# A DLRM tower with a two-layer CIN on one core: half of the packing copies move from VectorE to ScalarE

### Which function is being tuned?

```python
e  = stack([tbl_f[ids[:, f]] for f in range(26)], axis=1)         # 2048 x 26 x 32
x1 = einsum('bik,bjk,hij->bhk', e, e, W1) + b1[None, :, None]      # H = 128
x2 = einsum('bik,bjk,hij->bhk', x1, e, W2) + b2[None, :, None]     # H = 128
z  = sum(concatenate([x1, x2], axis=1), axis=-1)                   # 2048 x 256
h  = relu(concatenate([z, dense_ctx], axis=1) @ W_top1 + b_top1)   # 272 -> 512
h  = relu(h @ W_top2 + b_top2)                                     # 512 -> 256
y  = h @ W_top3
```

### Which lines change?

`pack` is split. A helper `pieces` holds the five copies of one half of the fields. VectorE now copies the second half (c = 1) and, after a semaphore, does the copies within `tsum` as before. ScalarE copies the first half (c = 0) and the four copies of the cross moments (`CROSS`), in a new `pack_half`; it stands behind `fill_diag` and ahead of `z_move` in ScalarE's step, and in the first tile ahead of `fill_diag`. The waits for a free `packs` and a complete `tsum` are made on both engines.

```diff
+        def pieces(copy, into, n, c):
+            first, second = 32 * 2 * c, 32 * (2 * c + 1)
+            own_at, other_at = c * TS + c * HF, c * TS + (1 - c) * HF
+            upper = slice(LOW, LOW + UPPER)
+            quadrant, slot = ONE_UPPER[c]
+            copy(into[first:first + UPPER, P28:P28 + N28, :], tsum[upper, n, other_at:other_at + N28, :])
+            copy(into[second:second + UPPER, P28 + NU_LAST, :], tsum[upper, n, other_at + N28, :])
+            copy(into[second:second + tri(SMALL), P28 + MU_SMALL:P28 + MU_SMALL + SMALL, :],
+                 tsum[0:tri(SMALL), n, own_at:own_at + SMALL, :])
+            copy(into[second:second + UPPER, P28 + MU_TALL:P28 + MU_TALL + HF - TALL, :],
+                 tsum[upper, n, own_at + TALL:own_at + HF, :])
+            return copy(into[32 * quadrant:32 * quadrant + UPPER, P1 + slot, :], tsum[upper, n, c * TS + ONE, :])
...
             def pack(t, n):
...
                 eng.wait_ge(t_out, UNITS * t + UNITS)
-                for c in range(2):
...
-                for j, (lo, hi) in enumerate(CROSS):
...
-                last.then_inc(pieces_out, 1)
+                pieces(nc.vector.tensor_copy, into, n, 1)
                 eng.wait_ge(pieces_out, t + 1)
...
+            def pack_half(t, n):
+                into = packs
+                if isinstance(t, int) and t == TILES - 1:
+                    into = last_packs
+                    eng.wait_ge(last_packs_zero, 1)
+                elif isinstance(t, int) and t < 1:
+                    eng.wait_ge(packs_zero, 1)
+                else:
+                    eng.wait_ge(z_full, t)
+                eng.wait_ge(t_out, UNITS * t + UNITS)
+                pieces(nc.scalar.copy, into, n, 0)
+                for j, (lo, hi) in enumerate(CROSS):
+                    last = nc.scalar.copy(into[32 * j:32 * j + HF, P1:P1 + hi - lo, :],
+                                          tsum[FIELD0:ROWS, n, HF + lo:HF + hi, :])
+                last.then_inc(pieces_out, 1)
...
                 if known and t == 0:
                     v_out(AFTER_V1, PREPS)
+                if known and t == 0:
+                    pack_half(t, n)
                 if not known or t < TILES - 1:
                     for half in range(2):
                         fill_diag(t + 1, 1 - n, half)
                 if known and t == TILES - 1:
                     h1_move(t - 2, i - 1, 1)
+                    pack_half(t, n)
+                if not known or 0 < t < TILES - 1:
+                    pack_half(t, n)
                 if not known or t >= 1:
                     z_move(t - 1, i - 1 + n, 1 - n)
```

More of the change, by code:

```diff
@@ L267, in build @@
         pieces_out, packs_ready = sem("pieces_out"), sem("packs_ready")
+        packs_zero = sem("packs_zero")
         last_packs_zero = sem("last_packs_zero")
@@ L564, in _ @@
             eng.wait_ge(top2_ready, 1)
-            nc.vector.memset(packs[:, :, :], 0.0).then_inc(dve_own, 1)
-            own += 1
-            eng.wait_ge(dve_own, own)
+            nc.vector.memset(packs[:, :, :], 0.0).then_inc(packs_zero, 1)
             def pack(t, n):
@@ L574, in pack @@
                     eng.wait_ge(last_packs_zero, 1)
-                elif not (isinstance(t, int) and t < 1):
+                elif isinstance(t, int) and t < 1:
+                    eng.wait_ge(packs_zero, 1)
+                else:
                     eng.wait_ge(z_full, t)
                 eng.wait_ge(t_out, UNITS * t + UNITS)
-                for c in range(2):
[L579 to L592, removed]
-                for j, (lo, hi) in enumerate(CROSS):
-                    last = nc.vector.tensor_copy(into[32 * j:32 * j + HF, P1:P1 + hi - lo, :],
-                                                 tsum[FIELD0:ROWS, n, HF + lo:HF + hi, :])
-                last.then_inc(pieces_out, 1)
+                pieces(nc.vector.tensor_copy, into, n, 1)
                 eng.wait_ge(pieces_out, t + 1)
```

### What does the profiler show before the change?

How to read it: one execution, slowest core, us unless ns; L and a number is a source line. 1 busy time by engine, 2 the same in 40 slices (tenths; PEclk the granted TensorE clock), 3 DMA queues, 4 the chain that set the end, 5 groups by cost and what they waited for, 6 DMA issues and landing times.

```text
span 564.8 us, 13710 instructions
## 1 busy us (share of the span) xinstructions
PE 506.6 (90%) x5314; PEld 491.9 (87%) x5314; DVE 452.1 (80%) x1253; ACT 254.6 (45%) x528; POOL 358.5 (63%) x275
## 2 busy tenths in 40 slices
PE   4859498977889998999997989999899999999997
PEld 4638498977889998999897989999899989999987
DVE  6654966939896979789897869798979898998652
ACT  7635463535434545354434345354445453555501
POOL 5663275764764887768786868777777877780100
PEclk9888699997979998999998999999999999999999
DMA  6510020201020202011110202020202020000000
GB/s 201 170 65 8 5 56 10 55 10 54 12 56 10 53 13 53 11 38 26 32 31 16 47 10 52 10 52 12 52 9 54 10 53 9 10 9 4 1 1 2
DMA packets 14050, 19.58 MB, mean 35 GB/s; under 512 B 5171, under 2 KB 11576, under 8 KB 13886
## 3 DMA queue, kind: packets, MB, share of 16 engines
q1 hardware_dynamic: 5502, 14.73, 7.2%
q0 software_dynamic: 8512, 4.38, 6.9%
HBM read 19.08 MB, written 0.01 MB: 34 GB/s over the span
## 4 chain that ended last, share of the span: by engine, by line
PE 85%; DVE 6%; issue 4%; ACT 2%; another core or an unknown queue 1%; DMA 1%; SPq 0%; DVEq 0%; ACTq 0%; POOLq 0%
PE psum L884 35%; PE psum L906 20%; PE psum L925 11%; PE psum L970 4%; PE psum L948 4%; PE psum L900 3%; DVE work L651 3%; PE psum L837 2%; PE psum L858 2%; PE psum L860 2%; DVE onehot L477 1%; ACT t_area L754 1%; PE psum L943 1%; PE psum L830 1%
## 5 line engine op out<-in xcount | busy, mean ns | idle before, releaser
L388 POOL DMA_INDIRECT emb<-in_tbl,idx x266 | 355.6, 1337 | 151.6 <-issue 64.7
L884 PE MATMUL psum<-diag,work 128*109 128x108 f32 x2048 | 214.0, 262 | 19.0 <-issue 10.2
L884 PEld LDWEIGHTS psum<-diag,work 128*109 128x109 f32 x2048 | 205.1, 178 | 22.6 <-issue 12.1
L754 ACT COPY t_area<-psum 109x432 f32<-109x432 f32 x256 | 128.5, 520 | 166.8 <-PE psum L884 144.2
L651 DVE TENSOR_TENSOR work<-embT 128x32 f32<-128x32 f32 (+12 forms) x416 | 129.1, 384 | 0.0
L906 PE MATMUL psum<-t_area,v 128*128 128x128 f32 x608 | 74.8, 281 | 5.3 <-issue 5.3
L906 PEld LDWEIGHTS psum<-t_area,v 128*128 128x128 f32 x608 | 72.1, 197 | 6.7 <-issue 6.7
L738 ACT COPY diag<-embT 32x416 f32<-32x416 f32 x128 | 69.9, 546 | 11.7 <-DVE embT L633 10.1
L925 PE MATMUL psum<-table_parts,onehot 125*128 125x96 bf16 x1350 | 62.7, 206 | 2.7 <-ACT v L725 1.7
L925 PEld LDWEIGHTS psum<-table_parts,onehot 125*128 125x128 bf16 x1350 | 60.5, 98 | 3.5 <-issue 2.6
L633 DVE STREAM_TRANSPOSE embT<-emb 128x416 f32<-128x416 f32 x32 | 30.8, 974 | 34.1 <-DMA emb<-in_tbl,idx 31.5
(11 more groups left out here) (103 smaller groups left out, 465.2 us busy)
## 6 DMA issues: line engine op xcount, KB each, us to landing
ids_all<-in_short_ids SPq DMA_DIRECT2D x15, 625.0 KB
emb<-in_tbl,idx POOLq DMA_INDIRECT x266
t_area<-in_L_rec_W SPq DMA_DIRECT2D x1, 1664.0 KB
work<-in_W_top SPq DMA_DIRECT2D x2, 512.0 KB
onehot<-in_tbl SPq DMA_DIRECT2D x5, 156.2 KB
onehot<-in_tbl SPq DMA_DIRECT2D x5, 125.0 KB
t_area<-in_L_rec_W SPq DMA_DIRECT2D x1, 338.0 KB, 2.8
idx<-in_ids SPq DMA_DIRECT2D x4, 52.0 KB, 1.8
```

Of the source, the lines that this page charges most:

```text
L388: eng.indirect_dma_start(emb[n][:, f * K:(f + 1) * K], None, tables[f], bass.IndirectOffsetOnAxis(ap=idx[:, t * F + f:t * F + f + 1], axis=0),
L754: nc.scalar.copy(dst, src).then_inc(t_out, 1)
L884: last = nc.tensor.matmul(dst[:, :, c * TS:(c + 1) * TS], pairs[:, half, g % HALF, c, :], diag[:, g, :, :], start=True, stop=True)
```

### What were the times without the change?

| quantity | value |
|---|---|
| median of three runs | 566.0 us (560.35 to 566.7) |
| profiled execution, own time | 566.63 us |
| its span | 564.8 us |
| PE busy | 506.6 us (90%) |
| DVE busy | 452.1 us (80%) |
| ACT busy | 254.6 us (45%) |
| POOL busy | 358.5 us (63%) |
| PE share of the chain that ended last | 85% |
| mean granted TensorE clock | 0.964 |

### What was expected?

TensorE was taken to bound the kernel from tile to tile; stalls of 32 us in 12 steps, 4.7 us in the last tile and 2 us in the first made about 39 us, or 605 us, taken as 600 us, range 586 to 610 us.

### Faster or slower?

Change in run time: +7.9%.

The changed kernel took 615.1 us (median of ten, 603.8 to 619.8) beside 564.2 us (558.8 to 570.4) for the kernel before in the same comparison. The ratio is 1.079 with a 95% interval of 1.070 to 1.088, which is some 44 us. The profiled execution took 606.3 us; its span is 604.4 us, 39.6 us longer than the span before.

What follows compares the result with a forecast made beforehand.

Steps and rivals of the forecast that it cites:

- VectorE's packing is off the path: In a middle step VectorE's packing ends long before `cin` reads it, so taking copies from VectorE gives little there.
- Nine copies of about 5.7 us: ScalarE's nine moved copies, at about 0.20 us plus 0.83 ns a column, come to about 5.7 us.
- The bank is free 7.0 us after `cin`: Unit 0's bank comes 7.0 us after `cin`, wanted at 4.34 us: TensorE stalls about 2.7 us in 12 steps, 32 us.
- The later waits absorb part of it: Later waits inside a step may absorb part of the loss, so 600 us was taken instead of 605 us.
- The last step: The last tile has no lookup between its units, so TensorE would stall about 4.7 us there.
- The first tile: In the first tile ScalarE packs after its weight copies and VectorE must wait for it, perhaps 2 us.
- The way to no loss: ScalarE's nine copies under about 3 us: no bank late, time about 558 us; no chance of its own given.

### Why the change made the kernel slower, and where the prediction stood

The main cause: ScalarE's nine copies wait for the end of `cin`, and so begin just when TensorE starts the next tile's units, whose PSUM banks only ScalarE empties. TensorE then waits for the first bank, 2.38 to 3.31 us in each of the twelve middle steps and 4.50 us in the last, and in half of the middle steps its clock falls to half around that wait. Ten copies that nobody reads, 5.2 us in all, made the kernel before 3.4% slower (2.6 to 4.2%) at the same place, with its packing untouched, and 0.4% slower (0.0 to 0.8%) in ScalarE's idle time ahead of the end of `cin`. Lengthened to the 5.7 us of the change they cost 6.2% (5.2 to 7.3%) at that place, on another chip. The whole change cost 7.9% (7.0 to 8.8%).

- **VectorE's packing is off the path, so relieving it gives little: held.** With VectorE made to repeat ScalarE's copies the kernel was 9.0% over the one before (8.3 to 9.7%), beside 7.9% (7.0 to 8.8%) for the change: a per cent or so may be VectorE's gain.
- **Nine copies of about 5.7 us: held.** They took 5.64 us (358.96 to 364.60).
- **The bank is free 7.0 us after `cin`, 4.34 us is when it is wanted, so 2.7 us of wait in each of 12 steps, 32 us: held.** Unit 0's copy ended 6.75 us after `cin`, and the wait was 2.46 us in that step; the twelve waits add up to 31.0 us. In the Trainium skill, "Perfetto Trace Analysis", section "Optimization Strategy", the same gap repeating on the engine that should be saturated can mean too little PSUM for the next tile. The gap repeats here too, at the same unit of every step, but the three banks were enough before, when they were emptied in time.
- **The later waits absorb part of it, 5 us: held, a little too small in size.** In the twelve middle steps TensorE's idle time rose by 23.8 us (14.2 to 38.0), 7.2 us less than the 31.0 us of the new wait.
- **The last step, 4.7 us: held**, 4.50 us. **The first tile, 2 us: too small.** VectorE stood 10.19 us there for ScalarE's last copy, and TensorE waited 3.2 us for the packing, a wait that the kernel before did not have. The stage from the last weights to `cin` of tile 1 grew by 5.2 us, some 2.7 us of it in TensorE's busy time.
- **The step that missed: the sum took TensorE's clock as unchanged.** It has waits only, and put the clock at nothing without a reason. The mean granted clock of the profiled executions fell from 0.964 to 0.941, and TensorE was busy 9.7 us longer (506.6 to 516.3) with the same 5314 matmuls. Its idle time rose by 29.9 us (58.2 to 88.1); the two make the 39.6 us by which the span grew. So 29.9 us of waits stand beside the 34 us that were forecast (566 to 600 us), and 9.7 us beside nothing. That 600 us came within 9 us of the 608.3 us on which the ratio rests is in part luck: some 4 us too much of waits covered a part of what the clock cost. The range of 586 to 610 us holds this median, near its end; the median of all ten executions, 615.1 us, lies above it.
- **The way to no loss, nine copies under 3 us in all: did not happen.** With five of the nine left on ScalarE the wait was 0.28 us in a middle step and 2.31 us in the last, and the times were 571.4 us and 583.0 to 584.1 us beside 556.1 us. A part of that loss is not explained.

That z is moved only behind the copies plays no part that shows: with z first the loss was 8.4% (7.8 to 8.9%).

How the clock follows is seen in the changed kernel in one step: the wait, and then the granted clock (stretch, length, busy times, granted clock in the third column from the end).

```profile
206.00:206.53 0.53, 0.00 (x1) 0.01 (x1) 0.43 (x2) 0.53 (x3) 0.52 (x1) 1.00 0.00 0
206.53:207.50 0.97, 0.97 (x10) 0.97 (x11) 0.94 (x4) 0.79 (x2) 0.00 (x0) 1.00 0.11 17
207.50:208.50 1.00, 1.00 (x10) 1.00 (x9) 0.97 (x3) 0.52 (x1) 0.00 (x0) 0.65 0.00 0
208.50:209.50 1.00, 1.00 (x7) 1.00 (x7) 0.97 (x3) 0.52 (x1) 0.58 (x1) 0.50 0.00 0
```

TensorE had stood 2.38 us up to 206.53 and restarted at full clock (2.4 GHz); from 208.50 on it was at half clock (1.2 GHz), with 7 matmuls in a us instead of 10. The granted clock fell to 0.50 around the restart in six of the twelve middle steps, after waits of 2.38 to 3.31 us, and stayed at 1.00 in the other six, after waits of 2.46 to 2.57 us.

What stays open: with the nine copies spread one by one over the next tile's units, so that no bank came late in the middle steps, the kernel was 8.2% slower: VectorE waited for the last copy, and TensorE 20.6 us in the middle steps for the looked-up rows that VectorE then made late. With that wait taken away too it was still 6.2% slower, with 17.9 us of pauses within the lookups for which the profile shows no releaser, and a clock of 0.95 in the middle steps. The 6.2% of the unread copies leave some 1.6% of the change's 7.9%; the first tile, which they did not touch, is a part of it, but the intervals overlap, and no run measured that part alone. A place for ScalarE's share of the packing that costs nothing was not found; with one `packs` buffer the idle time ahead of the end of `cin` is closed to it, and a second buffer was not tried.

### What carries over to other kernels?

Before work goes to an engine because it is idle, look at when it is idle and when the work may start: an engine at 45% can still be the one that must answer at once. Here the idle time lay just before an event, and the moved work was allowed only after it, ahead of the copy that frees a PSUM bank. The price of the wait was its length, less the other waits that went away, plus what TensorE's clock lost: 31.0 - 7.2 + 5.6 us, which is the 29.4 us that the twelve middle steps grew by.

### What did the runs show of the hardware?

Half a us more of wait came with a loss larger than its length. With unread copies of 5.2 us behind `cin` TensorE waited 2.0 us in a step, the mean granted clock of the profiled execution was 0.962 and the loss 3.4%; with 5.7 us it waited 2.5 us, the clock was 0.943 and the loss 6.2%. In the twelve steps TensorE was busy 341.8 us in the first and 353.7 us in the second with the same matmuls: the granted clock fell to 0.50 around three of the eleven restarts behind such copies in the first, and around all eleven in the second. The Trainium skill says in "Perfetto Trace Analysis", section "Matmul Optimizations", that the matmul engine "dynamically scales power based on utilization", so matmuls should run back to back. These two runs agree, with 11.9 us between them. They ran on different chips, though, where the kernel before took 557.3 and 565.2 us, and in the changed kernel the clock fell in only six of twelve steps with waits of 2.4 to 3.3 us. So the length of the wait alone does not settle it, and how much of the difference the half us made is not shown.

A ScalarE copy within the on-chip memory took 1.47 us for 1536 columns where VectorE's took 0.95 us, so moved work also grew: 85.9 us more on ScalarE for 61.9 us less on VectorE.
